# Convolution order, first loads, TensorE's loop bounds and the last group's end in a fused convolution and mixture-of-experts kernel

**Profile.** One profiled execution on the slowest core, in us unless ns is written; L12 is line 12 of the kernel. 1 busy time (PEld: TensorE's weight loads), 2 busy tenths in 40 slices (PEclk: granted clock), 3 DMA queues, 4 the chain that ended last, 5 costly groups with the idle time before them and its releaser, 6 DMA issues. The chain is left out here.

```text
span 1286.2 us, 36567 instructions
## 1 busy us (share of the span) xinstructions
PE 1251.1 (97%) x14628; PEld 622.3 (48%) x14628; DVE 849.1 (66%) x1495; ACT 820.8 (64%) x1046; POOL 666.8 (52%) x607
## 2 busy tenths in 40 slices
PE   6999989999999999999999999999999999999897
PEld 4789744444444444444444444444444444444553
DVE  5444656676677677677677677677677777666554
ACT  5677756666666666666666666666667666666443
POOL 0151514645665655665655665655665655665532
PEclk9999999999999999999999999999999999999899
DMA  9897502332333332343342343332343333333211
GB/s 215 198 200 198 109 16 59 87 81 58 79 87 79 86 82 56 79 93 72 86 87 56 74 94 72 87 86 65 68 89 78 81 87 75 65 84 75 57 30 30
DMA packets 262694, 111.28 MB, mean 87 GB/s; under 512 B 243336, under 2 KB 247008, under 8 KB 262624
## 3 DMA queue, kind: packets, MB, share of 16 engines
q1 hardware_dynamic: 261360, 108.87, 37.8%
q0 software_dynamic: 1264, 1.61, 0.6%
HBM read 84.25 MB, written 26.17 MB: 86 GB/s over the span
## 5 line engine op out<-in xcount | busy, mean ns | idle before, releaser
L1031 DVE SCALAR_TENSOR_TENSOR v<-ps,negb,wb 128x448 f32<-128x448 f32 x896 | 573.2, 679 | 309.9 <-PE ps L642 307.3
L843 ACT ACTIVATE h<-ps,bias 128x896 f32<-128x896 f32 x448 | 450.2, 1005 | 292.5 <-PE ps L620 289.5
L660 PE MATMUL ps<-v,wo 64*64 64x448 f32 x3584 | 449.3, 541 | 7.1 <-issue 6.8
L620 PE MATMUL ps<-xn,w 64*64 64x448 f32 x3584 | 444.7, 542 | 2.2 <-issue 2.1
L642 PE MATMUL ps<-h,w 64*64 64x448 f32 x3584 | 444.4, 538 | 1.7 <-issue 1.3
L495 POOL TENSOR_TENSOR sums<-sums 128x448 f32<-128x448 f32 x112 | 127.9, 1142 | 306.2 <-ACT sums L849 306.2
L642 PEld LDWEIGHTS ps<-h,w 64*64 64x64 f32 x3584 | 170.7, 133 | 174.8 <-issue 156.1
L660 PEld LDWEIGHTS ps<-v,wo 64*64 64x64 f32 x3584 | 158.3, 133 | 173.5 <-issue 159.1
L620 PEld LDWEIGHTS ps<-xn,w 64*64 64x64 f32 x3584 | 141.7, 132 | 188.9 <-issue 187.4
L489 POOL TENSOR_TENSOR o<-xin,gconst 128x448 f32<-128x448 f32 x112 | 126.2, 1139 | 162.4 <-DMA out<-o 97.1
L499 POOL TENSOR_TENSOR o<-o,sums 128x448 f32<-128x448 f32 x112 | 133.6, 1193 | 8.8
(11 more groups left out here) (167 smaller groups left out, 552.1 us busy)
## 6 DMA issues: line engine op xcount, KB each, us to landing
xa<-in_x SPq DMA_DIRECT2D x128, 196.0 KB, 5.0
xin<-in_x SPq DMA_DIRECT2D x224, 112.0 KB, 2.8
out<-o SPq DMA_DIRECT2D x224, 112.0 KB, 2.5
spread<-rs_rows SPq DMA_DIRECT2D x108, 224.0 KB, 4.2
wb<-gate_rows SPq DMA_DIRECT2D x54, 112.0 KB, 2.8
rs_rows<-rs SPq DMA_DIRECT2D x54, 7.0 KB
gate_rows<-wT SPq DMA_DIRECT2D x54, 1.8 KB
rows<-in_L_ffn_g POOLq DMA_DIRECT2D x2, 256.0 KB, 4.7
```

Source lines behind the costliest of these rows:

```text
L620: last = mm(ps[64 * two:64 * two + 64, L1_BANKS + ab, 0:NG], w1[half, P * q + C * two:P * q + C * two + C], xn[half, s, g, :], start=True, ...
L660: last = mm(ps[64 * par:64 * par + 64, ACC_BANKS + low, 0:NG], wo[rows_, 2 * Q + d, :], v[rows_, u % 2, par, d, :], start=(Q == 0 and d == ...
L843: A(h[:, u % 2, i], ps[:, L1_BANKS:L1_BANKS + 2, 0:NG], ACT.Relu, bias=bias[:, 0, q:q + 1]).then_inc(h_done[i], 1)
L1031: last = V.scalar_tensor_tensor(out=v[:, u % 2, ab, d, :].rearrange("p (b w) -> p b w", w=W), in0=ps[:, L2_BANKS[ab] + d, 0:NG].rearrange( ...
```

**Starting point.**

| what | value |
| --- | --- |
| time, median of 3 runs | 1285.11 us (1285.0 to 1286.29) |
| profiled execution, its own time | 1287.97 us |
| its span | 1286.2 us |
| TensorE busy (matmul) | 1251.1 us, 97% of the span |
| VectorE, ScalarE, GpSimd busy | 849.1 us, 820.8 us, 666.8 us |
| TensorE's idle time in 1150 to 1286.2 us put down to issue | 6.8 us ahead of layer 3, 1.1 us ahead of layer 2 |
| DMA share of 5 to 10, 10 to 15, 15 to 20, 35 to 40 us | 1.00, 1.04, 1.04, 0.58 |
| TensorE busy in 1160 to 1200, 1210 to 1220 us | 37.73 of 40 us, 6.57 of 10 us |
| granted TensorE clock in 15 to 30, 35 to 40, 1210 to 1220 us | 1.00, 0.78, 0.74 |

**Reference program.**

```python
def reference(x, ...):
    # block 1: channel-wise layer norm, sign, 3x3 convolution with sign weights, batch norm, clip
    v = _ln_c(x)                                   # only its sign is used: x minus the channel mean
    bw = weight - mean(weight per output channel); bw = bw / std(bw)
    sw = 2.0 ** round(log2(mean(|bw|)))            # one scale per output channel
    y = conv3x3(sign(v), sign(bw) * sw, padding=1)
    yn = (y - mean_bhw(y)) * rsqrt(var_bhw(y) + 1e-5) * gamma + beta
    x = x + clip(yn, -1, 1)
    # block 2: tokens (64 channels), layer norm, 8 experts of two hidden layers, gates from the batch mean
    t = to_tokens(x); n = layernorm(t)
    w = softmax(mean(n, axis=batch) @ Wr + br)
    h = relu(bn1(n @ W1[e] + b1)); h = relu(bn2(h @ W2[e] + b2))
    t = t + sum_e w[:, e] * (h @ Wo[e] + bo[e])
    return from_tokens(t)
```

**Patch.** At the beginning: SyncE issues the images first, and the first pair's second half as two separate groups (`s_third`); the convolution's weights are loaded by ScalarE's queue and gamma later by GpSimd's. ScalarE takes the weights' sign with the negated mean as a bias, VectorE copies the turned weights, and the weights' scale is worked out during the first pair. Three groups instead of four are centred ahead, the fourth follows in the loop, and the convolution takes the groups in the order 1, 2, 3, 0. In the second stage TensorE's loop covers chunks 1 to 26, and only chunk 27 stands behind it. In the last unit both parts of layer 2 stand ahead of the preceding unit's layer 3, layer 3's first half waits for half of VectorE's work only, VectorE adds the last group's sums from PSUM straight into `o`, and the last group is stored by two queues.

```diff
-        N_CW, N_W2, N_FFN = 4, 3, 29
+        N_CW, N_W2, N_FFN = 2, 3, 31
+        CONV_ORDER = (1, 2, 3, 0)
+        LEAD = 3
...
-        LOOPED = (RP - 1 - 2) // 2 * 2
+        LOOPED = RP - 2
...
-                for h in range(2):
-                    sp.dma_start(cwt[64 * h:64 * h + 64], cw).then_inc(s_cw, 16)
-                    sp.dma_start(gb[64 * h:64 * h + 64, 0:1], gamma.rearrange("(c o) -> c o", o=1)).then_inc(s_cw, 16)
-
...
-                for m in range(TWOS):
+                def load_first_images():
+
+                    for first, groups, landed in ((0, 2, s_xa[0][0]), (2, 1, s_third), (3, 1, s_xa[0][1])):
+                        for n in range(2):
+                            for h in range(2):
+                                top = RP * h + KG * first
+                                xb = x[n ^ h, :, top:top + KG * groups, :].rearrange("c k w -> c (k w)")
+                                sp.dma_start(xa[64 * h:64 * h + 64, 0, n, first:first + groups].rearrange("p g e -> p (g e)"), xb).then_inc(landed, 16)
+
+                load_first_images()
+                for m in range(1, TWOS):
                     load_images(m)
...
-                    if not left:
-                        store(k, G - 1)
 
                 body_of_chunks(chunk)
+                sp.wait_ge(last_summed, 1)
+                sp.dma_start(out[BG * (G - 1):, :, RP - 1, :].rearrange("b c w -> c b w"), o[0:64, BG * (G - 1):]).then_inc(stored[G - 1], 16)
...
-                    if not left:
-                        add_upper(k, G - 1)
...
-                    if g % (GA // 2) == 0:
+                    if isinstance(m, int) and m == 0 and g == 2:
+                        pe.wait_ge(s_third, N_XA)
+                    elif g != 1:
                         pe.wait_ge(s_xa[slot][g // (GA // 2)], N_XA * turn + N_XA)
...
-                def conv_images(m, slot, g):
-
-                    if g == 0:
-                        pe.wait_ge(a_signed, GA * m + GA + 2)
-                    pe.wait_ge(a_kept, GA * m + g + 1)
+                def conv_images(m, slot, n):
+
+                    g = CONV_ORDER[n]
+                    if n < 2:
+                        pe.wait_ge(a_signed, GA * m + LEAD + n + 2)
+                    pe.wait_ge(a_kept, GA * m + n + 1)
...
                 pe.wait_ge(s_centre, 1)
-                for g in range(GA):
+                for g in range(LEAD):
                     centre_images(0, 0, 0, g)
-                pe.wait_ge(s_act, 3)
+                pe.wait_ge(s_convw, 1)
                 with pe.Fori(0, TWOS // 2 - 1) as r:
                     for i in range(2):
-                        for g in range(GA):
-                            centre_images(2 * r + (i + 1), r + i, 1 - i, g)
-                            conv_images(2 * r + i, i, g)
+                        for n in range(GA):
+                            if n:
+                                centre_images(2 * r + (i + 1), r + i, 1 - i, n - 1)
+                            else:
+                                centre_images(2 * r + i, r, i, LEAD)
+                            conv_images(2 * r + i, i, n)
                 for m in (TWOS - 2, TWOS - 1):
-                    for g in range(GA):
-                        if m + 1 < TWOS:
-                            centre_images(m + 1, (m + 1) // 2, 1, g)
-                        conv_images(m, m % 2, g)
+                    for n in range(GA):
+                        if n == 0:
+                            centre_images(m, m // 2, m % 2, LEAD)
+                        elif m + 1 < TWOS:
+                            centre_images(m + 1, (m + 1) // 2, 1, n - 1)
+                        conv_images(m, m % 2, n)
...
-                def layer3(k, u, d, follows=True):
+                def layer3(k, u, d, follows=True, ends=False):
 
                     unit, g, Q = UNITS * k + u, u // QUADS, u % QUADS
                     if d == 0:
                         if not follows:
                             pe.wait_ge(v_done[0], unit + 2)
-                        pe.wait_ge(v_done[1], unit + 2)
+                        if ends:
+                            pe.wait_ge(last_half, 1)
+                        else:
+                            pe.wait_ge(v_done[1], unit + 2)
                         if isinstance(k, int) and k == 0 and u == 0:
                             pe.wait_ge(g_done, 1)
                         if Q == 0:
                             pe.wait_ge(sums_kept, G * k + g + 1)
                         pe.sem_inc(l3_free, 1)
+                    elif ends:
+                        pe.wait_ge(v_done[1], unit + 2)
...
                         if u or not first:
                             layer2(k, u, 0, first, left)
                         prep_point(prep, k, s, left, POINTS * u + 1)
+                        if not some_follows:
+                            layer2(k, u, 1, first, left)
                         if some_before:
                             layer3(*before, 0)
                         prep_point(prep, k, s, left, POINTS * u + 2)
                         if some_follows:
                             layer1(*following, 1)
                         prep_point(prep, k, s, left, POINTS * u + 3)
-                        layer2(k, u, 1, first, left)
+                        if some_follows:
+                            layer2(k, u, 1, first, left)
                         prep_point(prep, k, s, left, POINTS * u + 4)
                         if some_before:
                             layer3(*before, 1)
                         prep_point(prep, k, s, left, POINTS * u + 5)
                     if not left:
                         for d in range(2):
-                            layer3(k, UNITS - 1, d, False)
+                            layer3(k, UNITS - 1, d, False, True)
...
                 with pe.Fori(0, LOOPED // 2) as r:
                     chunk(2 * r + 1, 1, False, 2)
                     chunk(2 * r + 2, 0, False, 2)
-                for k in range(LOOPED + 1, RP):
-                    chunk(k, k % 2, False, min(RP - 1 - k, 2))
+                chunk(RP - 1, 1, False, 0)
...
-                act.wait_ge(s_dve, 6)
-                A(bn[:, 8:9], bn[:, 7:8], ACT.Sqrt, scale=1.0 / (C * TAPS - 1)).then_inc(s_act, 1)
-                A(cwsign[:], cwt[0:64].rearrange("p ci ky kx -> p ky kx ci"), ACT.Sign).then_inc(s_act, 1)
-                act.preload_act_table_set("natural_log_exp_and_others")
-                act.wait_ge(s_pe, 1)
-                A(convw[:, 0:8].rearrange("p t c -> p (t c)"), ps[:, CONV_BANKS[1], :], ACT.Copy)
-                A(convw[:, 8], ps[:, CONV_BANKS[1] + 1, 0:C], ACT.Copy).then_inc(s_act, 1)
+                for hi in range(2):
+                    act.dma_start(cwt[64 * hi:64 * hi + 64], cw).then_inc(s_cw, 16)
+                act.preload_act_table_set("sqrt_and_others")
+                act.wait_ge(s_dve, 3)
+                A(cwsign[:], cwt[0:64].rearrange("p ci ky kx -> p ky kx ci"), ACT.Sign, bias=bn[0:64, 3:4]).then_inc(s_act, 1)
...
-                act.wait_ge(s_zero, 2)
-                for g in range(GA):
+                act.wait_ge(s_zero, 1)
+                for g in range(LEAD):
                     sign_images(0, g)
                 for m in range(TWOS):
-                    for g in range(GA):
-                        if m + 1 < TWOS:
-                            sign_images(m + 1, g)
-                        keep_images(m, g)
+                    for n in range(GA):
+                        if n == 0:
+                            sign_images(m, LEAD)
+                        elif m + 1 < TWOS:
+                            sign_images(m + 1, n - 1)
+                        keep_images(m, n)
+                    if m == 0:
+                        act.wait_ge(s_dve, 6)
+                        A(bn[:, 8:9], bn[:, 7:8], ACT.Sqrt, scale=1.0 / (C * TAPS - 1)).then_inc(s_act, 1)
+                    if m == TWOS - 7:
+                        act.preload_act_table_set("natural_log_exp_and_others")
                     if m == TWOS - 5:
                         fold_roots()
...
-                    if not left:
-                        take_upper(k, G - 1)
...
                 body_of_chunks(chunk)
+                act.wait_ge(last_summed, 1)
+                act.dma_start(out[BG * (G - 1):, :, 2 * RP - 1, :].rearrange("b c w -> c b w"), o[64:128, BG * (G - 1):]).then_inc(stored[G - 1], 16)
...
-                V.memset(sgn[:], 0.0)
+                V.memset(sgn[:], 0.0).then_inc(s_zero, 1)
+
+                count = [0]
+
+                def step(ins):
+
+                    count[0] += 1
+                    ins.then_inc(s_dve, 1)
+                    dve.wait_ge(s_dve, count[0])
+
+
+                dve.wait_ge(s_const, 3)
+                step(V.tensor_copy(identb[:], ident[0:64, 0:64]))
+                dve.wait_ge(s_cw, 16 * N_CW)
+                raw = cwt[:].rearrange("p a b c -> p (a b c)")
```

(22 more changed lines are left out.)

**Outcome.** The edit saved 1.3% of the run time.

The changed kernel takes 1268.88 us (median of 4 runs, 1267.37 to 1270.18) against 1285.7 us (4 runs, 1285.0 to 1287.07) for the kernel before in the same comparison: 16.8 us less, a ratio of 0.9867 with a 95% interval of 0.985 to 0.9885. The forecast was 1273 us, 1267.5 to 1278.5 us: 12.2 us off the 1285.11 us that were known of the kernel before.

A forecast was written before the change was run, and what follows sets the result against it. TensorE, 97% busy, was taken to bound the kernel. Beginning 3.5, loop 6 and end 3.7 us sum to 13.2 us, less 1 us for a possibly lower clock, giving 1273 us, range 1267.5 to 1278.5 us.

The forecast's parts named there:

- beginning: First convolution and first stage: pair 1 lands about 1.3 us earlier and groups are done ahead, together 3.5 us less.
- loop: Second stage's chunks 25 and 26, moved from straight code into TensorE's loop: 6 us less.
- end: After the last chunk: VectorE's additions 1.9 us, reordered last unit 1.2 us, two queues 0.6 us, together 3.7 us less.
- the price of the loop's exit: Behind TensorE's loop: 2.3 us of idle time in 1160 to 1200 us should stay, perhaps with a clock dip.
- What it let go: Straight code of chunks 25 and 26: gaps of 3.44 and 1.51 us and about 2.6 us of slow clock should go.
- this gap stays as it was: First pass of the convolution's loop: the 2.1 us issue gap was to stay.
- 1 us aside for a lower clock: At the beginning: 1 us off the sum, since the wait for pair 1 between convolutions may lower the clock.
- the gain of the order: First convolution no longer waits for pair 1: 2 groups ahead at about 2.2 us; with pair 1's earlier landing, 3.5 us.
- The two additions by VectorE: After the last layer 3: about 0.7 us each, replacing 0.92 + 1.13 + 1.13 us on ScalarE and GpSimd, 1.9 us less.
- The reordered last unit: At the end: the new order ends layer 3 about 1.2 us sooner.
- Two queues for the last store: At the very end: two queues spare one issue, 0.6 us less.
- The forecast's rival: Large loop shifted: 13 turns each meet a gap of some 1.5 us, 20 us more, about 1293 us; slower 0.03.

**Why the prediction came out right, and which of its terms were off.**

The time fell by 16.8 us, from 1285.7 to 1268.88 us. The forecast was 1273 us, 12.2 us off the 1285.11 us it started from, and its range of 1267.5 to 1278.5 us holds the result. The direction and the three places (beginning, loop, end) were right. The sizes of two of the three terms were not, and the third came out at its number by other parts, which is luck.

**The main cause: two chunks fewer in straight code.** With TensorE's new loop bounds alone the kernel took 1274.35 us against 1286.77 us, 12.4 us less. TensorE turns the gates once a chunk; from one such turn, a landmark, to the next the two chunks fell from 40.33 and 48.94 us to 38.31 and 38.25 us. TensorE's code comes in by blocks (3.25 packets of 16.4 KB a straight chunk). Behind the loop ten packets came in, and TensorE stood still for 1.09 to 3.44 us at four of them, while 840 us inside the loop showed no such packet. With the loop one turn shorter the kernel was 6.9 us slower (1293.67 us), and the gaps moved with the loop's exit. That a gap is a wait for code is read from where the packets and the gaps stand; the cost of the straight form is measured.

**The step that failed: what the straight code cost, and what would stay.** The forecast gave the loop 6 us. It took the gap of 1.2 us and that of 1.1 us in 1160 to 1200 us for the price of the loop's exit, which would stay and perhaps bring a fall of the clock. But the first of them, at 1174.9 us, stood over 20 us behind the exit (by an estimate about 1150 us, from the landmark at 1145.58 us and the unit of 4.8 us, an eighth of a chunk, behind it), and in the kernel with the new bounds nothing of the two is left. What it let go, gaps of 3.44 and 1.51 us and 2.6 us for the clock, adds up to 7.5 us; it booked 6 us, and gave no sum for the other 1.5 us. And it counted idle time and one fall of the clock only, 9.8 us in all: the two chunks took 2.0 and 10.6 us more than two in the loop, of which 7.2 us were idle. Reading the distance from one landmark to the next would have given these 12.6 us at once. That straight code behind the loop costs time was right, the term was mis-sized: 6 against 12.4 us.

**The beginning: 3.5 us forecast, 3.5 us measured, by other parts.** With the new beginning alone the kernel took 1283.23 us, 3.5 us less (the 95% interval is about 2 to 5 us). In the changed kernel's trace the first stage ends 2.85 us sooner (154.40 against 157.25 us), made of 2.5 us from the order of the work, 2.5 us from a smaller gap in the first pass of the convolution's loop (1.27 instead of 2.10 us, with no fall of the clock to 0.83 behind it), and a loss of 2.1 us. The forecast had said that this gap stays as it was and had set 1 us aside for a lower clock; the gain of the order was 1 us smaller than said. The loss was not foreseen: ScalarE's table load and the six activations of the folded roots stood right ahead of the sign that the next convolution but one waits for, now that only three groups are signed ahead, and TensorE waited 0.42 and 1.70 us. With that work moved by one group both waits went, but the kernel's time stayed within the spread of its runs (1267.93 against 1268.88 us).

**The end: 3.7 us forecast, about 2 us found.** This term was read from traces, and only its reordered unit has a run of its own. The two additions by VectorE take 1.4 us where ScalarE and GpSimd took 3.4 us, 2.0 us less where the forecast had 1.9 us. The reordered last unit was given 1.2 us and is worth none: with the old order back the last matmul ended 42.52 us behind the last landmark, against 42.80 us. Two queues for the last store were given 0.6 us, and spared 0.1 us (3.5 against 3.6 us from the last sum to the end). That the trace shows 3.6 us less behind the last landmark is no proof of the forecast: with the new loop alone this stretch already took 49.8 instead of 51.35 us.

The errors: 6.4 us too little for the loop, nothing off for the beginning as a whole, 1.6 us too much for the end, and 1 us taken off for a lower clock that didn't come. Together they would make 18.0 us (12.2 + 6.4 - 1.6 + 1) where 16.8 us were measured; the terms come from different comparisons, whose intervals are 3 to 5 us wide each, and the rest isn't placed. The forecast's rival, a loop whose 13 turns each meet a gap, didn't come: a chunk in the loop took 38.3 us before and after.

**What to carry to other kernels.**

To price straight code against a loop, measure from one landmark to the same one in the next pass, in both forms, and don't add up the idle rows: the idle time misses the slow matmuls beside it (10.6 us more for one chunk here, with 6.0 us of idle rows). When few repetitions are left behind a loop, look whether they can go in, even where they lack some of the body's work on other engines; two chunks moved in were worth 12.4 us here. Ahead of the loop the case is another: chunk 0 in straight code and the loop's first pass cost at most 3.0 us in four chunks, so measure the place and not the form alone. And when a queue's lead is cut by a group, look at every lump of work that its supplier does in between, and at which item comes right behind it.

**What the runs showed of the hardware that wasn't expected.**

- Straight code on TensorE behind the loop costs 1.8 to 10.6 us per chunk of 38.3 us (40.15 to 48.94 us in six chunks of two kernels). Its gaps keep their distance from the loop's exit: with the loop one turn shorter they stood two chunks earlier, ahead of the same instructions. A loop body of two chunks, by an estimate about 107 KB (6.5 packets of 16.4 KB), runs without gaps and is brought in once: from 310 to 1150 us no packet of code for TensorE came.
- Most packets of code cost little. Ten between 190 and 310 us made no gap above 0.2 us, and of the ten behind the loop of the kernel before four made one of 1.09 to 3.44 us. Why those four stays open.
- The loop's exit itself costs nothing that shows: in the changed kernel the first hesitation is 0.3 us (1246.33 to 1247.40 us, where 0.75 us is usual), 2 us behind a packet of code at 1245.1 us. By an estimate from the last landmark in the loop (1219.06 us) and one unit of some 4.8 us that follows it, the exit lies at about 1224 us, over 20 us ahead of that.
- With the loads, spreads and stores of the last three chunks made thin, which cut the data traffic from 49 to 7 GB/s (1205 to 1245 us), the two gaps there stayed at 1.24 and 1.51 us; the burst of data accounts for 2.2 us of the longest one, which had been 3.44 us. Behind the gap of 3.44 us the clock was granted at 0.50, 1.2 GHz, for 5 us (1215 to 1220 us); behind one of 1.24 us it stayed at 1.00. A gap's length alone doesn't decide it: with the new beginning alone it stayed at 1.00 behind a gap of 2.89 us (1210 to 1220 us) and was 0.82 behind one of 2.06 us (1225 to 1230 us).
- The first pass of the convolution's loop has gaps of 2.10, 2.04 + 1.28 and 0.79 + 2.65 us in three kernels with the old beginning, and of 1.27, 1.42, 1.00 and 0.44 us in four with the new one. Packets of code come in there too; in the kernel before one came at 30.0 us, 0.7 us ahead of the gap, and in the changed kernel one at 26.3 us, 1.5 us ahead of it. Why the gaps are smaller stays open; so part of the beginning's gain has a cause that wasn't tested.
